# Layer normalisation, weight transposes and the fp4 feed-forward layer merged into one stage, with the weight loads issued one stage earlier

**Profile.** One profiled execution on the slowest core, in us unless ns is written; L12 is line 12 of the kernel. 1 busy time (PEld: TensorE's weight loads), 2 busy tenths in 40 slices (PEclk: granted clock), 3 DMA queues, 4 the chain that ended last, 5 costly groups with the idle time before them and its releaser, 6 DMA issues. The chain is left out here.

```text
span 1661.8 us, 33522 instructions
## 1 busy us (share of the span) xinstructions
PE 1439.6 (87%) x13860; PEld 949.9 (57%) x13874; DVE 1117.3 (67%) x2291; ACT 621.2 (37%) x1285; POOL 150.9 (9%) x178
## 2 busy tenths in 40 slices
PE   6999999999999986997675999999698977795786
PEld 3677777777777763344645444444355553685342
DVE  5477777777888776604875767756477773757575
ACT  2454455444544522231033110110388871234332
POOL 2300000000000000400020000000000012340000
PEclk9999999999999997999888899999799998897999
DMA  6344434435445334000005000000445511004001
GB/s 243 121 163 141 152 130 166 139 126 182 160 156 166 116 109 133 0 0 3 4 1 209 0 1 0 0 0 0 180 176 208 204 55 45 2 2 152 0 0 51
DMA packets 55333, 153.60 MB, mean 92 GB/s; under 512 B 11885, under 2 KB 16749, under 8 KB 49050
## 3 DMA queue, kind: packets, MB, share of 16 engines
q1 hardware_dynamic: 50074, 134.82, 23.6%
q0 software_dynamic: 5120, 16.78, 2.6%
HBM read 117.73 MB, written 33.85 MB: 91 GB/s over the span
## 5 line engine op out<-in xcount | busy, mean ns | idle before, releaser
L731 ACT ACTIVATE l0x_prob<-l0x_prob,l0x_negmax 128x512 f32<-128x512 f32 x128 | 91.0, 712 | 114.9 <-DVE l0x_negmax L805 114.9
L589 PE MATMUL bank<-l0x_upper_v,l0x_ctxT 128*128 128x512 f32 x256 | 106.1, 414 | 2.0 <-DVE l0x_V L784 2.0
L576 PE MATMUL bank<-l0x_ctxT,l0x_upper_k 128*128 128x512 f32 x256 | 106.7, 417 | 1.3 <-PEq L271 1.3
L1100 DVE CUSTOM_DVE_ANT_0 l1x_prob<-bank,l1x_zeros 128x512 f32<-128x512 f32 x128 | 80.8, 687 | 32.7 <-PE bank L997 32.7
L591 PE MATMUL bank<-l0x_upper_v,l0x_ctxT_lower 128*128 128x512 f32 x256 | 100.9, 394 | 0.0
L578 PE MATMUL bank<-l0x_ctxT,l0x_lower_k 128*128 128x512 f32 x256 | 100.7, 393 | 0.0
L590 PE MATMUL bank<-l0x_lower_v,l0x_ctxT 128*128 128x512 f32 x256 | 100.6, 393 | 0.0
L577 PE MATMUL bank<-l0x_ctxT_lower,l0x_upper_k 128*128 128x512 f32 x256 | 100.2, 391 | 0.0
L1010 PE MATMUL bank<-ident,l1x_prob 128*128 128x128 f32 x512 | 80.7, 286 | 12.9 <-ACT l1x_prob L1063 10.1
L1063 ACT ACTIVATE l1x_prob<-l1x_prob,l1x_negmax 128x512 f32<-128x512 f32 x128 | 91.2, 715 | 0.8 <-DVE l1x_negmax L1100 0.8
L1737 ACT ACTIVATE f_silu<-bank 128x512 f32<-128x512 f32 (+1 forms) x24 | 13.5, 561 | 197.2 <-PE bank L1691 197.2
(11 more groups left out here) (272 smaller groups left out, 3119.1 us busy)
## 6 DMA issues: line engine op xcount, KB each, us to landing
l0x_ctx<-in_ctx SPq DMA_DIRECT2D x16, 1024.0 KB, 5.2
turned_context<-l0x_whole POOLq DMA_DIRECT2D x64, 256.0 KB, 2.4
l1x_KT<-turned_context SPq DMA_DIRECT2D x16, 1024.0 KB, 7.0
l1x_ctx<-in_ctx SPq DMA_DIRECT2D x16, 1024.0 KB, 4.8
fp_weight<-l0x_weight_piece SPq DMA_DIRECT2D x24, 352.0 KB, 4.8
f_raw<-fp_weight SPq DMA_DIRECT2D x3, 2816.0 KB, 17.4
l0x_abs_piece<-in_L_ffn_w_gate SPq DMA_DIRECT2D x16, 512.0 KB, 4.3
l0x_abs_piece<-in_L_ffn_w_up SPq DMA_DIRECT2D x16, 512.0 KB, 5.5
```

The costliest lines, as they stand in the source:

```text
L576: nc.tensor.matmul(bank[:, :], w.upper_k[:, kc, cols], c, start=kc == 0, stop=False)
L589: nc.tensor.matmul(bank[:, :], c, w.upper_v[:, kc, :], start=kc == 0, stop=False)
L731: nc.scalar.activation(w.prob[r][:, :], w.prob[r][:, :], ACT.Exp, scale=-1.0, bias=w.negmax[:, p:p + 1], accum_out=w.rowsum[:, b % 2, p:p ...
L1100: nc.vector.tensor_tensor_reduce(prob(k, r)[:, :], score[r][:, :], w.zeros[:, :], 1.0, 3e38, ALU.add, ALU.min, w.negmax[:, p:p + 1]).then_ ...
```

**Old kernel.**

| | before |
|---|---|
| time, median of 3 runs (us) | 1667.21 (1666.99 to 1671.73) |
| time of the profiled execution (us) | 1663.56 |
| its span (us) | 1661.8 |
| mean granted TensorE clock over the span | 0.953 |
| TensorE busy | 1439.6 us, 87% |
| VectorE busy | 1117.3 us, 67% |
| ScalarE busy | 621.2 us, 37% |
| GpSimd busy | 150.9 us, 9% |

**Computes.**

```python
yn = ((y - mean) * jax.lax.rsqrt(var + LN_EPS)).reshape(b, t, c)
yn = yn * ln_w + ln_b
return yn @ W_o                      # added to x
...
def fp4_quant_dequant(x):            # blocks of 16 along the last dim
    scale = jnp.max(jnp.abs(xb), axis=-1, keepdims=True) / 6.0
    scale = jnp.maximum(scale, jnp.float32(1e-12))
    xn = xb / scale
    idx = jnp.searchsorted(_MID, jnp.abs(xn))
    q = _GRID[idx] * jnp.sign(xn) * scale
...
x = x + ffn(_layernorm(x))           # silu(q(x) @ q(w_gate).T) * (q(x) @ q(w_up).T), then q(h) @ q(w_down).T
```

**Patch.**

`wkv_out` now issues the three weight loads on SyncE. For that the raw weights are placed on memory that the recurrence has finished with. The stage `ln3` and `fp4_weights` are gone as blocks; the turns of the normalised tiles into `XNT` are gone altogether. In the one block `fp4_layer`, VectorE normalises tile 0 alone and quantises it straight from `XN`; TensorE turns the weight pieces at the same time; ScalarE copies the first 17 pieces alone, and from piece 17 on it shares them with VectorE; after the pieces VectorE normalises tiles 1 to 7. GpSimd waits for all 8 tiles before it copies tile 1.

```diff
@@ -1479,7 +1479,7 @@
                                                 ALU.mult).then_inc(halved, 1)
 
 
-def wkv_out(nc, g, w):
+def wkv_out(nc, g, w, loads):
 
     s = lambda n: g.sems.take(f"wkvout_{n}")
     summed, mean_done, centred, squared, var_done = s("summed"), s("mean"), s("centred"), s("squared"), s("var")
@@ -1489,6 +1489,10 @@
     spread = lambda ap: ap.unsqueeze(2).to_broadcast([P, WHEADS, WHD])
 
     with nc.Block() as block:
+        @block.sync
+        def _(sp):
+            loads(sp)
+
         @block.gpsimd
         def _(pool):
@@ -1585,54 +1589,27 @@
 
 def fp4_loads(g, d, w):
 
-    loaded = [g.sems.take(f"fp4w_loaded{i}") for i in range(3)]
-
     def loads(sp):
         for i in range(3):
             flat = d.fp4[i].rearrange("p n -> (p n)").rearrange("(r n) -> r n", n=INTER0 if i == 2 else D)
-            sp.dma_start(w.raw[i][:, :, :], flat.rearrange("(r p) n -> p r n", p=P)).then_inc(loaded[i], 16)
-
-    return loads, loaded
-
-
-def fp4_weights(nc, g, w, loaded):
...
-            for j in range(1, len(pieces), 2):
-                dve.wait_ge(turned, j + 1)
-                nc.vector.tensor_copy(*copy(j)).then_inc(copied[1], 1)
+            sp.dma_start(w.raw[i][:, :, :], flat.rearrange("(r p) n -> p r n", p=P)).then_inc(g.fp4_loaded[i], 16)
+
+    return loads
+
+
+
+
+FP4_PIECES = ([(i, r, 0, 512) for i in range(2) for r in range(IC0)] + [(2, r, at, n) for r in range(CH) for at, n in N0])
+VECTOR_FROM = 17
+
+
+def copied_by_vector(j):
+
+    return j >= VECTOR_FROM and j % 2 == 1
+
+
+
+FP4_COPIES = [list(itertools.accumulate(int(copied_by_vector(j) == by) for j in range(len(FP4_PIECES)))) for by in (False, True)]
 
 
 def peeled(eng, body, n):
@@ -1651,6 +1628,10 @@
     xq_ready, xq_step, xq_full, x_ready = s("xq_ready"), s("xq_step"), s("xq_full"), s("x_ready")
     gate_up_full, silu_done, hidden_done = s("gate_up_full"), s("silu_done"), s("hidden_done")
     step, turn_full, turned, out_full, x_done = s("step"), s("turn_full"), s("turned"), s("out_full"), s("x_done")
+    stats_done, aggr_done, var_eps, std_done, rstd_done, normed = (s(f"ln_{n}") for n in ("stats", "aggr", "var_eps", "std",
...
@@ -1662,11 +1643,22 @@
         body(TILES - 2, False, False, False)
         body(TILES - 1, False, True, False)
 
+    def weight_copy(j):
+
+        i, r, at, n = FP4_PIECES[j]
+        return ((w.gateT, w.upT, w.downT)[i][:, at // P:(at + n) // P, r * P:(r + 1) * P],
+                g.bank[j % 8][:, 0:n].rearrange("p (c n) -> p c n", n=P))
+
+    def copied(eng, j):
+
+        by = int(copied_by_vector(j))
+        eng.wait_ge(weight_copied[by], FP4_COPIES[by][j])
+
     with nc.Block() as block:
         @block.gpsimd
         def _(pool):
 
-            nc.gpsimd.tensor_copy(w.xq[:, :], g.XN[:, 0, :]).then_inc(xq_ready, 1)
+            pool.wait_ge(normed, TILES)
             with pool.Fori(1, TILES) as t:
 
                 pool.wait_ge(xq_full, t)
@@ -1674,6 +1666,20 @@
 
         @block.tensor
         def _(pe):
+            def turn_weights():
+
+                for j, (i, r, at, n) in enumerate(FP4_PIECES):
+                    if j == 0 or FP4_PIECES[j - 1][0] != i:
+                        pe.wait_ge(g.fp4_loaded[i], 16)
+                    if j >= 8:
+                        copied(pe, j - 8)
+                    for c in range(n // P):
+                        last = nc.tensor.transpose(g.bank[j % 8][:, c * P:(c + 1) * P],
+                                                   w.raw[i][:, r, at + c * P:at + (c + 1) * P], g.ident[:, :])
+                    last.then_inc(weight_turned, 1)
+                for j in range(len(FP4_PIECES) - 8, len(FP4_PIECES)):
+                    copied(pe, j)
+
             def turn_tokens(t, bank):
                 pe.wait_ge(xq_step, t * Q_STEPS + Q_STEPS)
                 for c in range(CH):
@@ -1716,6 +1722,7 @@
                                            start=kc == 0, stop=kc == IC0 - 1)
                 ins.then_inc(out_full, 1)
 
+            turn_weights()
             turn_tokens(0, work[0])
             gate_up(0, True)
             turn_tokens(1, work[0])
@@ -1748,7 +1755,19 @@
                 if more:
                     token_copy(t + 2)
 
+            def root(k):
+
+                lo, hi = GROUPS[k]
+                act.wait_ge(var_eps, k + 1)
+                nc.scalar.activation(g.rstd[:, 1, lo:hi], g.rstd[:, 0, lo:hi], ACT.Sqrt).then_inc(std_done, 1)
+
+            root(0)
+            for j in range(len(FP4_PIECES)):
+                if not copied_by_vector(j):
+                    act.wait_ge(weight_turned, j + 1)
+                    nc.scalar.activation(*weight_copy(j), ACT.Copy).then_inc(weight_copied[0], 1)
             token_copy(0)
+            root(1)
             silu(0, True)
             token_copy(1)
             over_tiles(act, body)
@@ -1757,12 +1776,33 @@
         def _(dve):
             quantise = Quantiser(nc, w.qtmp)
 
+            def normalise(k):
+
+                lo, hi = GROUPS[k]
+                for t in range(lo, hi):
+                    nc.vector.bn_stats(g.stats[:, t, :], g.X[:, t, :]).then_inc(stats_done, 1)
+                dve.wait_ge(stats_done, hi)
+                for t in range(lo, hi):
+                    nc.vector.bn_aggr(g.mean_var[:, t, :], g.stats[:, t, :]).then_inc(aggr_done, 1)
+                dve.wait_ge(aggr_done, hi)
+                nc.vector.tensor_scalar(g.rstd[:, 0, lo:hi], g.mean_var[:, lo:hi, 1], LN_EPS, None, ALU.add).then_inc(var_eps, 1)
+                dve.wait_ge(std_done, k + 1)
+                nc.vector.reciprocal(g.rstd[:, 2, lo:hi], g.rstd[:, 1, lo:hi]).then_inc(rstd_done, 1)
+                dve.wait_ge(rstd_done, k + 1)
+                for t in range(lo, hi):
+                    nc.vector.tensor_scalar(g.XN[:, t, :], g.X[:, t, :], g.mean_var[:, t, 0:1], g.rstd[:, 2, t:t + 1],
+                                            ALU.subtract, ALU.mult).then_inc(normed, 1)
+
             def tokens(t, first):
-                dve.wait_ge(xq_ready, t + 1)
+                src = g.XN[:, 0, :] if first else w.xq[:, :]
+                if first:
+                    dve.wait_ge(normed, 1)
+                else:
+                    dve.wait_ge(xq_ready, t)
                 for q in range(Q_STEPS):
                     if not (first and q == 0):
                         dve.wait_ge(xq_step, t * Q_STEPS + q)
-                    quantise(q, w.xq[:, :], w.xq[:, :], D).then_inc(xq_step, 1)
+                    quantise(q, w.xq[:, :], src, D).then_inc(xq_step, 1)
 
             def hidden(t, first):
                 if first:
@@ -1792,7 +1832,13 @@
                 dve.wait_ge(out_full, t + 1)
                 nc.vector.tensor_tensor(g.X[:, t, :], g.X[:, t, :], work[1][:, :], ALU.add).then_inc(x_done, 1)
 
+            normalise(0)
             tokens(0, True)
+            for j in range(len(FP4_PIECES)):
+                if copied_by_vector(j):
+                    dve.wait_ge(weight_turned, j + 1)
+                    nc.vector.tensor_copy(*weight_copy(j)).then_inc(weight_copied[1], 1)
+            normalise(1)
             tokens(1, False)
             hidden(0, True)
             over_tiles(dve, body)
@@ -2320,6 +2366,7 @@
     g = Group()
     g.arena, g.sems = a, Semaphores(nc)
     g.out_stored = nc.alloc_semaphore("out_stored")
+    g.fp4_loaded = [nc.alloc_semaphore(f"fp4_loaded{i}") for i in range(3)]
     g.X = a("X", [P, TILES, D], F32)
     g.XN = a("XN", [P, TILES, D], F32)
@@ -2421,16 +2468,19 @@
 
     def fp4_buffers():
         w = Group()
-        w.raw = [a(f"f0_raw{i}", [P, IC0, D], F32) for i in range(2)]
-        after_weights = a.top
-        a.top = a.top - 2 * INTER0 * CH * 4
-        w.x, w.xq = a("f0_x", [P, CH, P], F32), a("f0_xq", [P, D], F32)
-        w.silu, w.h, w.hq, w.hT = (a(f"f0_{n}", [P, INTER0], F32) for n in ("silu", "h", "hq", "hT"))
-        a.top = after_weights
-        w.gateT, w.upT = (a(f"f0_{n}", [P, CH, INTER0], F32) for n in ("gateT", "upT"))
-        w.downT = a("f0_downT", [P, IC0, D], F32)
-        w.raw.append(a("f0_raw2", [P, CH, INTER0], F32))
-        w.qtmp = quantiser_buffers("f0", D)
+        wide, size = [P, IC0, D], IC0 * D * 4
+
+        w.raw = [a.over("f0_raw0", wide, F32, "tm_mixed0", 2 * CH * TOK * 4 - size), a.over("f0_raw1", wide, F32, "tm_kT"),
+                 a.over("f0_raw2", [P, CH, INTER0], F32, "tm_Wk")]
+        w.gateT, w.upT = (a.over(f"f0_{n}", [P, CH, INTER0], F32, below) for n, below in (("gateT", "tm_XX"), ("upT", "tm_mixed2")))
+        w.downT = a.over("f0_downT", wide, F32, "tm_mixed0", 2 * CH * TOK * 4 - size)
+        w.silu, w.h, w.hq, w.hT = (a.over(f"f0_{n}", [P, INTER0], F32, "tm_kT", i * INTER0 * 4)
+                                   for i, n in enumerate(("silu", "h", "hq", "hT")))
+        at = lambda name, shape, k: a.over(name, shape, F32, "XNT", k * D * 4)
+        w.x, w.xq = at("f0_x", [P, CH, P], 0), at("f0_xq", [P, D], 1)
+        t = w.qtmp = Group()
```

(19 more changed lines are left out.)

**Effect.** Run time went down by 1.5%.

The kernel after takes 1642.54 us (median of 4 runs, 1639.45 to 1646.26), against 1667.1 us before (4 runs, 1662.24 to 1671.73): ratio 0.9854, 95% interval 0.9818 to 0.989, that is 24.6 us less, between 18 and 30.

The account below looks back on a forecast made before the run. Engines waiting in a row bounded the path to the first gate product, TensorE what follows. Gate 24 us earlier plus 2.5 us on its first product gave about 26.5 us less: 1640.7 us, range 1636 to 1647.

Parts of the forecast that it names:

- The path ahead of the gate product: From the fp4 stage's start to the first gate product: gate starts about 17 us after the stage, 24 us earlier.
- ScalarE's 25 copies: During weight turning: ScalarE's copying remains on the path, 17 pieces alone and 8 of the remaining 17, 13.6 us.
- The clock: At the first gate product: TensorE comes from work almost without a pause, so 2.5 us of 3 come back.
- The gain is kept: Behind the gate: TensorE sets the pace, busy 212 of 219 us; tile 1's gate product follows near 915, not 941.67.
- The other side: Recurrence's output stage: 26 us of loads slow three engines to half speed, ending at 1670 us; no separate chance given.
- the forecast gain of 26.5 us: Whole kernel: sum of the earlier gate start, 24 us, and the shorter first gate product, 2.5 us.

**Why the prediction was right.**

The forecast was 1640.7 us with a range of 1636 to 1647, and 1642.54 us was measured. The main cause of the gain is that the normalisation of eight tiles and the quantisation of tile 0 no longer stand before and behind the turning of the weights but run beside it, while the earlier loads keep the turning from waiting for weights: the first gate product starts 16.77 us after the start of the fp4 stage instead of 41.46 us, and TensorE, which sets the pace behind it, keeps that lead.

- **The path ahead of the gate product.** I forecast a start about 17 us after the stage, 24 us earlier; it is 16.77 us, 24.7 us earlier. The parts: 13.3 us because the turning begins with the stage instead of behind the normalisation; 4.8 us because it runs in 14.60 us, without the pause of 2.95 us for the last weight and the slower turns behind it (44 in 6.69 us, where the first 88 took 9.80); 6.6 us because tile 0 is already quantised when it ends. About 3 of the 13.3 us belong to something else that the change drops, the turns of the normalised tiles into `XNT`: before, VectorE had normalised all tiles at 886.85 us, but ScalarE's last copy of those turns ended at 889.84 us, and the weights were turned from 890.15 us. No run took these turns away alone.
- **What sets the length of the turning.** Here my reason was wrong though the number was near. I took ScalarE's 25 copies, 13.6 us, as the pace, with 1.3 us until they start: 14.9 us. The 132 turns ran back to back in 14.60 us at a granted clock of 1.00, and they took 14.60 us as well with the early loads alone (the kernel before, its loads issued one stage earlier), where VectorE and ScalarE shared all copies in turn: TensorE's own rate sets it, and ScalarE waited for TensorE before each of its last four copies. The trace of before would have said so: there the first 88 turns took 9.80 us, which gives 14.7 us for 132. That the sum came right all the same is luck: the two bounds are nearly equal here.
- **The clock.** I counted 2.5 us back on the first gate product, because TensorE would come to it from work almost without a pause; it was 3.06 us (6.76 to 3.70). Before, TensorE idled 6.9 us for the quantised tile and then ran at a granted clock of 0.54 on average, which is mostly the lower of the two levels (1.2 GHz); after, it came from 14.60 us of turns with pauses of 0.85 and 0.69 us and ran at 1.00, the upper (2.4 GHz). With the early loads alone the idle time stayed, and the product took 5.83 us at 0.62; why that is less than 6.76 us after the same idle time stays open.
- **The gain is kept.** Tile 1's gate product came 27.75 us earlier relative to the stage; the whole stretch to the next normalisation became 27.4 us shorter. TensorE is busy 209.8 of 216 us in the tiles behind, as it was before (212.1 of 219), so no other engine became the one that sets the pace there. The seven tiles that VectorE normalises later, and tile 1's quantisation, fit beside tile 0's gate and up products: VectorE had tile 1 quantised at 908.95 us, and TensorE ended those products at 914.60 us.
- **The other side did not happen.** I had put the case that the loads slow the stage that they were moved into, the recurrence's output. That stage took 44.25, 44.17 and 43.94 us with the loads beside it, 43.97 and 44.10 us without. The Trainium skill, page "SBUF — State Buffer", section "SBUF: two separate sides", says that the engines' ports and the DMA's ports into SBUF are separate and cannot contend. These five traces agree.
- **Why the change has to be made whole.** The stretch to the next normalisation gets 4.5 us shorter with the early loads alone (whole kernel 1663.09 us) and 11.2 us with the merging alone, its loads issued only at the start of the merged stage (1657.27 us), but 27.4 us with both; 11.7 us belong to neither part. Before, the normalisation hid most of the loads. Whoever takes the normalisation away from the front uncovers the loads (with the merging alone TensorE waits 10.6 us into the stage for the first weight), and whoever takes only the loads away finds the normalisation still there. Within the merging, splitting off tile 0 is worth 5.1 us up to the gate product: with all tiles normalised first it starts 21.91 us after the stage's start. That rests on the trace; the times, 1645.3 us against 1642.54, do not tell the two kernels apart.
- **27.4 us in the stretch, 24.6 us in the medians.** The attention layers and all behind them, the same code in every kernel, took 478.6 us before, 481.8 after, and 479.2, 482.5 and 478.9 in the three other traces; the start of the fp4 stage lay between 876.9 and 884.0. So the 2.8 us between the two figures are of the size by which unchanged stages vary from run to run; the times' interval of 18 to 30 us holds both, and the forecast gain of 26.5 us lies between them. What causes that variation was not looked into.

**What to carry to other kernels.**

Between two stages that keep one engine busy, write down for every engine when it must start and what for; what a busy engine in between does not need (here a normalisation and a quantisation that only the later product reads) can run beside it, and only the first tile of it has to be ready. Two waits that cover each other have to be taken away together: look at what the one you remove was hiding before you price it. The Trainium skill, page "Perfetto Trace Analysis", section "Optimization Strategy", says that interleaving stretches with different busiest engines may improve performance. This trace bears it out: with VectorE's normalisation and quantisation of tile 0 beside TensorE's turning, the first gate product comes 16.77 us after the stage's start instead of 41.46, of which the early loads alone account for 4.7 us.

**What the runs showed of the hardware.**

TensorE's granted clock rose during fp32 turns alone. In the kernel with the merging alone TensorE had idled 12.41 us; the windows of its first turns, with nothing else on TensorE (columns as above):

```profile
894.64:897.64 3.00, 3.00 (x14) 3.00 (x15) 0.00 (x0) 1.34 (x3) 0.00 (x0) 0.50 1.06 390
897.64:901.20 3.56, 3.50 (x32) 3.26 (x30) 0.00 (x0) 3.54 (x8) 0.00 (x0) 0.99 1.06 392
902.07:907.10 5.03, 5.02 (x44) 4.78 (x44) 1.38 (x2) 4.12 (x9) 0.00 (x0) 1.00 1.01 414
```

The first 14 turns ran at 0.50, the lower of the two levels (1.2 GHz), the next 32 at 0.99, the upper. Pauses of 0.93 and 1.93 us for the next weights did not bring it down again. In the kernel before, behind a pause of 2.95 us, the granted clock was 0.75 over the last 44 turns:

```profile
902.90:909.60 6.70, 6.69 (x44) 6.45 (x44) 3.32 (x5) 3.08 (x6) 0.00 (x0) 0.75 0.00 0
```

And copies out of PSUM by ScalarE came closer together when several were queued: 11 of 128x512 in 5.47 us, 0.50 us each, where one that waited for TensorE took 0.60 us (both in the kernel after).
